# Graph-convolution stage: steps regrouped between turns on all engines, turns written out

### What is the reference?

```python
x = x + _L0_gnn_ref(_layernorm(x), adj, ...)
x = x + _L0_ffn_ref(_layernorm(x), ...)       # its rows come back in expert order, times prob
x = x + _L1_gnn_ref(_layernorm(x), adj, W, b)
x = x + _L1_ffn_ref(_layernorm(x), ...)

def _L1_gnn_ref(x, adj_hat, W, b):
    diag = jnp.diagonal(adj_hat, axis1=-2, axis2=-1)
    d = adj_hat.sum(axis=-1) - diag
    d_inv_sqrt = jnp.power(d, -0.5)
    dad = d_inv_sqrt[:, :, None] * adj_hat * d_inv_sqrt[:, None, :]
    h = jnp.einsum('bnd,od->bno', x, W) + b
    return jnp.einsum('bnm,bmo->bno', dad, h)
```

### Which lines change?

It regroups the steps between turns and their order within a turn, on every engine. A group's steps are spread over seven turns (offsets +3 to -4 on GpSimd and VectorE), where they took five before. `C_HH`, `C_HL` and the `rs` and `nb` tiles of both norms get two buffers, with waits one group looser. All turns are written out as straight code with constant addresses.

```diff
-            NORM[k] = dict(st=..., mv=..., ve=..., rs=c.take(PER), nb=c.take(PER))
+            shared = dict(st=c.take(PER, 6), mv=c.take(PER, 2), ve=c.take(PER))
+            for j in range(2):
+                NORM[f"{k}{j}"] = dict(shared, rs=c.take(PER), nb=c.take(PER))
-        C_HH = c.take(PER, D, dt=F16)
-        C_HL = c.take(PER, D, dt=F16)
+        C_HH = [c.take(PER, D, dt=F16) for _ in range(2)]
+        C_HL = [c.take(PER, D, dt=F16) for _ in range(2)]
...
 GpSimd
-            for n in range(GROUPS + 3):
-                if 3 <= n:
-                    ln_power(Group(0, n - 3), "E", E)
-                if n < GROUPS:
-                    ln_power(Group(0, n), "C", C)
-                if n + 2 < GROUPS:
-                    c_gather(Group(0, n + 2))
+            for n in range(-2, GROUPS + 3):
+                g = Group(0, n)
+                if g.plus(3).live() and g.plus(3).n > 1:
+                    c_gather(g.plus(3))
+                if g.plus(2).live():
+                    ln_power(g.plus(2), f"C{g.parity}", C)
+                if g.plus(-2).live():
+                    ln_power(g.plus(-2), f"E{g.parity}", E)
...
 ScalarE
             def c_h_hi(g):
-                reached(act, C["y"], g.n)
+                reached(act, C["y"], g.n - 1)
...
             def c_body(g):
-                if g.plus(-1).live():
-                    c_h_hi(g.plus(-1))
+                if g.plus(1).live():
+                    c_norm(g.plus(1))
                 if g.live():
-                    c_x_hi(g)
+                    c_h_hi(g)
+                if g.plus(-3).live():
+                    e_norm(g.plus(-3))
+                if g.plus(1).live():
+                    c_x_hi(g.plus(1))
                 if g.plus(-3).live():
                     e_x_hi(g.plus(-3))
-                if g.plus(-2).live():
-                    e_norm(g.plus(-2))
-                if g.plus(1).live():
-                    c_norm(g.plus(1))
-
-            c_norm(Group(0, 0))
-            over_groups(act, c_body, 5, 3)
+
+            for n in range(-1, GROUPS + 3):
+                c_body(Group(0, n))
...
 VectorE
             def c_hlo(g):
-                reached(dve, C["y"], g.n)
+                reached(dve, C["y"], g.n - 1)
...
             def e_stats(g):
-                reached(dve, E["xn"], g.n)
+                reached(dve, E["xn"], g.n - 1)
...
             def c_body(g):
+                if g.live():
+                    c_xlo(g)
+                if g.plus(-1).live():
+                    c_hlo(g.plus(-1))
+                if g.plus(-3).live():
+                    ln_shift(f"E{g.plus(-3).parity}", g.n - 2, E)
+                if g.plus(-4).live():
+                    e_xlo(g.plus(-4))
+                if g.plus(2).live():
+                    c_add(g.plus(2))
+                    c_stats(g.plus(2))
                 if g.plus(-2).live():
                     c_out(g.plus(-2))
                     e_stats(g.plus(-2))
-                if g.plus(-1).live():
-                    c_hlo(g.plus(-1))
-                if g.plus(1).live():
-                    c_add(g.plus(1))
-                    c_stats(g.plus(1))
-                if g.live():
-                    c_xlo(g)
-                if g.plus(-2).live():
-                    ln_shift("E", g.n - 1, E)
-                if g.plus(-3).live():
-                    e_xlo(g.plus(-3))
-                if g.plus(1).live():
-                    ln_shift("C", g.n + 2, C)
+                if g.plus(2).live():
+                    ln_shift(f"C{g.parity}", g.n + 3, C)
...
-            over_groups(dve, c_body, 5, 3)
+            for n in range(-2, GROUPS + 4):
+                c_body(Group(0, n))
...
 TensorE
             def c_body(g):
-                if g.plus(-3).live():
-                    e_transpose(g.plus(-3))
-                if g.live():
-                    c_transpose(g)
                 if g.live():
                     c_hidden(g)
                 if g.plus(-1).live():
                     c_neighbours(g.plus(-1))
+                if g.plus(1).live():
+                    c_transpose(g.plus(1))
+                if g.plus(-3).live():
+                    e_transpose(g.plus(-3))
...
-            over_groups(pe, c_body, 5, 3)
+            for n in range(-1, GROUPS + 3):
+                c_body(Group(0, n))
```

More of the change, by code:

```diff
@@ L289, in build @@
         for k in ("C", "E"):
-            NORM[k] = dict(st=c.take(PER, 6), mv=c.take(PER, 2), ve=c.take(PER), rs=c.take(PER), nb=c.take(PER))
+            shared = dict(st=c.take(PER, 6), mv=c.take(PER, 2), ve=c.take(PER))
+            for j in range(2):
+                NORM[f"{k}{j}"] = dict(shared, rs=c.take(PER), nb=c.take(PER))
         C_Y = [c.take(PER, D) for _ in range(2)]
@@ L630, in _ @@
             pool.wait_ge(T["places"], 1)
-            c_gather(Group(0, 0))
-            c_gather(Group(0, 1))
-            for n in range(GROUPS + 3):
-                if 3 <= n:
-                    ln_power(Group(0, n - 3), "E", E)
-                if n < GROUPS:
-                    ln_power(Group(0, n), "C", C)
-                if n + 2 < GROUPS:
-                    c_gather(Group(0, n + 2))
+            for n in range(2):
+                c_gather(Group(0, n))
+            for n in range(-2, GROUPS + 3):
[6 more added lines that the diff above has]
+                    ln_power(g.plus(-2), f"E{g.parity}", E)
             pool.wait_ge(R["go"], 1)
@@ L833, in c_norm @@
                 reached(act, C["xT"], g.n)
-                ln_normalise(lambda t: C_XN[:, t], tile_of(X, g), "C", g.n + 1, C)
+                ln_normalise(lambda t: C_XN[:, t], tile_of(X, g), f"C{g.parity}", g.n + 1, C)
             def c_x_hi(g):
@@ L843, in c_h_hi @@
                 act.wait_ge(C["dis"], 1)
-                reached(act, C["y"], g.n)
+                reached(act, C["y"], g.n - 1)
                 for t in range(PER):
-                    nc.scalar.activation(C_HH[:, t], PS[:, 2 + 3 * g.parity, t * D:(t + 1) * D], ACT.Copy, scale=C_DIS[:, bass.ds(g.n * PER + t, 1)]).then_inc(C["h_hi"], 1)
+                    nc.scalar.activation(C_HH[g.parity][:, t], PS[:, 2 + 3 * g.parity, t * D:(t + 1) * D], ACT.Copy, scale=C_DIS[:, bass.ds(g.n * PER + t, 1)]).then_inc(C["h_hi"], 1)
             def e_norm(g):
                 reached(act, E["mean"], g.n - 1)
-                ln_normalise(lambda t: E_XN[g.parity][:, t], tile_of(X, g), "E", g.n + 1, E)
+                ln_normalise(lambda t: E_XN[g.parity][:, t], tile_of(X, g), f"E{g.parity}", g.n + 1, E)
             def e_x_hi(g):
@@ L1213, in c_add @@
                 dve.wait_ge(gathered[g.parity], (g.half + 1) * PER * 16)
-                reached(dve, C["xn"], g.n)
                 for t in range(PER):
@@ L1221, in c_stats @@
                 dve.drain()
-                ln_stats(g, "C", C)
+                reached(dve, C["xn"], g.n - 1)
+                ln_stats(g, f"C{g.parity}", C)
             def c_xlo(g):
@@ L1230, in c_hlo @@
                 dve.wait_ge(C["h_hi"], g.n * PER + PER)
-                reached(dve, C["y"], g.n)
+                reached(dve, C["y"], g.n - 1)
                 for t in range(PER):
-                    last = nc.vector.scalar_tensor_tensor(C_HL[:, t], PS[:, 2 + 3 * g.parity, t * D:(t + 1) * D], C_DIS[:, bass.ds(g.n * PER + t, 1)], C_HH[:, t], ALU.mult, ALU.subtract)
+                    last = nc.vector.scalar_tensor_tensor(C_HL[g.parity][:, t], PS[:, 2 + 3 * g.parity, t * D:(t + 1) * D], C_DIS[:, bass.ds(g.n * PER + t, 1)], C_HH[g.parity][:, t], ALU.mult, ALU.subtract)
                 last.then_inc(C["h_lo"], 1)
@@ L1245, in e_stats @@
             def e_stats(g):
-                dve.wait_ge(T["prob"], 1)
                 dve.wait_ge(C["x3"], g.n + 1)
-                reached(dve, E["xn"], g.n)
-                ln_stats(g, "E", E)
+                reached(dve, E["xn"], g.n - 1)
+                ln_stats(g, f"E{g.parity}", E)
             def e_xlo(g):
@@ L1259, in c_body @@
                     e_stats(g.plus(-2))
-                if g.plus(-1).live():
-                    c_hlo(g.plus(-1))
-                if g.plus(1).live():
-                    c_add(g.plus(1))
-                    c_stats(g.plus(1))
-                if g.live():
-                    c_xlo(g)
-                if g.plus(-2).live():
-                    ln_shift("E", g.n - 1, E)
-                if g.plus(-3).live():
-                    e_xlo(g.plus(-3))
-                if g.plus(1).live():
-                    ln_shift("C", g.n + 2, C)
+                if g.plus(2).live():
+                    ln_shift(f"C{g.parity}", g.n + 3, C)
             dve.wait_ge(A["dis"], GROUPS)
             nc.vector.tensor_scalar(C_DIS, DIS[:], UNSCALE, None, ALU.mult).then_inc(C["dis"], 1)
-            c_add(g0)
-            c_stats(g0)
-            ln_shift("C", 1, C)
-            over_groups(dve, c_body, 5, 3)
+            for n in range(-2, GROUPS + 4):
+                c_body(Group(0, n))
             dve.wait_ge(E["mean"], GROUPS)
```

(2 more changed lines are left out.)

### What does the profiler show before the change?

The page is one execution under the profiler, slowest core; times in us unless marked ns, Lnnn a source line. Parts: engine busy times, 40 slices in busy tenths (PEclk is TensorE's granted clock), DMA queues, the critical chain, the costliest instruction groups (busy, mean ns, idle before and its releaser), DMA issues. The chain is left out here.

```text
span 976.0 us, 25377 instructions
## 1 busy us (share of the span) xinstructions
PE 760.9 (78%) x8231; PEld 571.4 (59%) x8231; DVE 576.0 (59%) x1894; ACT 517.6 (53%) x1075; POOL 380.2 (39%) x408
## 2 busy tenths in 40 slices
PE   2899999994998998579999625655557498878882
PEld 1566666662675766436666414544446388878882
DVE  4788888875243343446555346666665466676662
ACT  2677777776345445167877424444445245445452
POOL 4566666641245445400000075545431014444444
PEclk9999999996578678579999955555555599999997
DMA  3811111000000000146766511100000377788881
GB/s 95 213 34 32 32 32 32 16 2 22 11 23 33 22 22 33 54 154 220 253 230 228 180 41 28 28 22 22 22 11 1 130 274 285 287 306 306 300 308 50
DMA packets 99695, 107.18 MB, mean 110 GB/s; under 512 B 18444, under 2 KB 63412, under 8 KB 99640
## 3 DMA queue, kind: packets, MB, share of 16 engines
q1 hardware_dynamic: 94576, 97.28, 29.3%
q0 software_dynamic: 4096, 8.40, 2.9%
q10 hardware_dynamic: 968, 0.79, 0.3%
HBM read 20.71 MB, written 14.16 MB: 36 GB/s over the span
## 5 line engine op out<-in xcount | busy, mean ns | idle before, releaser
L553 POOL TENSOR_TENSOR WORK<-WORK,NEGH 128x4 f32<-128x4 f32 (+1 forms) x144 | 115.9, 808 | 297.6 <-DVE WORK L955 221.2
L625 POOL DMA_INDIRECT WORK<-rows_out,POS x64 | 61.7, 963 | 164.6 <-DMA rows_out<-XN 147.1
L762 ACT ACTIVATE WORK<-X,WORK 128x128 f32 (+1 forms) x128 | 51.3, 480 | 80.2 <-DVE WORK L971 80.2
L895 ACT ACTIVATE PS<-PS 128x512 f32<-128x512 f32 x64 | 37.8, 590 | 89.9 <-PE PS L1403 89.9
L1186 DVE TENSOR_TENSOR XN<-XN 128x512 f16<-128x512 f32 x72 | 49.8, 692 | 55.5 <-ACT XN L816 55.5
L1503 PE MATMUL PS<-SLOT,WORK 128*128 128x8 f32 x512 | 78.6, 295 | 3.7 <-ACT WORK L779 3.7
L1503 PEld LDWEIGHTS PS<-SLOT,WORK 128*128 128x128 f32 x512 | 77.2, 242 | 5.3 <-ACT WORK L779 5.3
L1401 PE MATMUL PS<-WORK,FW1H 128*128 128x512 f16 x136 | 63.5, 467 | 17.3 <-ACT WORK L779 8.3
L611 POOL DMA_INDIRECT rows_in<-XN,POS x64 | 62.4, 975 | 27.2 <-issue 17.2
L1600 PE MATMUL PS<-BROW,ONE 2*128 2x128 f16 x64 | 18.1, 283 | 69.7 <-DVE WORK L1227 69.7
L1653 PE MATMUL PS<-CHOSEN,EBIAS 128*128 (+1 forms) x192 | 42.9, 279 | 32.5 <-DMA WEXP<-WEXP 25.3
(11 more groups left out here) (291 smaller groups left out, 2797.2 us busy)
## 6 DMA issues: line engine op xcount, KB each, us to landing
WEXP<-WEXP SPq DMA_DIRECT2D x96, 256.0 KB, 2.4
WORK<-WEXP SPq DMA_DIRECT2D x72, 288.0 KB, 2.5
WORK<-WEXP SPq DMA_DIRECT2D x48, 256.0 KB, 2.4
SLOT<-WEXP SPq DMA_DIRECT2D x48, 256.0 KB, 2.5
XN<-rows_in SPq DMA_DIRECT2D x72, 64.0 KB, 1.8
rows_out<-XN SPq DMA_DIRECT2D x18, 256.0 KB, 2.9
X<-x SPq DMA_DIRECT2D x16, 256.0 KB, 2.8
out<-WORK SPq DMA_DIRECT2D x16, 256.0 KB, 2.5
```

The source lines that it names most:

```text
L553: nc.gpsimd.tensor_tensor(dst, src, NEGH[:, 0:k], ALU.pow).then_inc(s_out, 1)
L625: nc.gpsimd.indirect_dma_start(out=C_Y[g.parity][:, t], out_offset=None, in_=ROWS_OUT[:, :], in_offset=bass.IndirectOffsetOnAxis(ap=POS[:, ...
L762: last = nc.scalar.activation(dst(t), src(t), ACT.Identity, bias=NORM[k]["nb"][:, t:t + 1], scale=NORM[k]["rs"][:, t:t + 1])
```

### How fast was the old version?

| what | value |
|---|---|
| median of 3 runs | 982.56 us (979.95 to 986.19) |
| the profiled execution | 978.12 us, span in the trace 976.0 us |
| TensorE busy, whole span | 760.9 us (78%) |
| VectorE busy, whole span | 576.0 us (59%) |
| ScalarE busy, whole span | 517.6 us (53%) |
| GpSimd busy, whole span | 380.2 us (39%) |
| from 565 to 760 us, per 15 us: TensorE busy | 4.82 to 11.16 us |
| same stretch: VectorE busy | 7.16 to 10.72 us |
| same stretch: granted TensorE clock | 0.50 to 0.61 of full speed |

### What was predicted before the run?

The stage was taken as bound by TensorE and VectorE waiting for each other, not by an engine; 39 us gained in turns, less 5 to 7 us for filling, net about 33: 982.6 - 33 = 950 us, range 937 to 967.

### Faster or slower?

Faster: a run takes 5.4% less time than it did.

The changed kernel takes 927.22 us in the median of four runs (923.86 to 934.45) against 982.01 us before; the ratio is 0.946, 95% interval 0.943 to 0.950. The profiled execution took 923.86 us. A ratio here compares fast executions alone: of the ten of the old order written out, three counted as slow, the profiled one among them.

What follows compares the result with a forecast made beforehand.

Steps and rivals of the forecast that it cites:

- the ring: In the output stage, TensorE and VectorE wait for each other each turn, 4.8 and 3.5 us; the change breaks this.
- the filling: Before the first output, one more gather, sum and statistics from the deeper pipeline: 5 to 7 us given back.
- 15 turns of 8.3 us each: Steady turns of the stage fall from 10.9 to 8.3 us, 15 times: 39 us gained.
- a longer ring: From one product with W to the next, at half clock; sets the turn, not VectorE, at about 8.3 us.
- handing over: Handing over within the path from one product with W to the next: some 0.4 us of its 8.3 us.
- the lower end of the range: Whole kernel near 937 us, were VectorE the only limit on the stage's turns.
- VectorE's floor: VectorE's time per turn of the stage without its wait for TensorE's adjacency product: 10.9 - 3.5 = 7.4 us.
- The feared way out: ScalarE or GpSimd arrives last, turns stay near 10.9 us, about 990 us; slower by over 1% got 0.04.

### Why the time fell by more than was forecast

**The main cause.** Before, TensorE and VectorE waited for each other in every turn: VectorE sat 3.5 us until the product with the adjacency was done, TensorE 4.8 us until VectorE had written the low half of the normalised x. The new order takes both from a turn earlier, and two buffers for the halves of the product with W let ScalarE and VectorE write a group's halves before TensorE has read those of the group before. A full turn, between 11.1 and 11.9 us before, fell to 7.64 us, and the stage, from VectorE's scaling of `DIS` to its copy of the means, from 203.6 to 152.4 us. With the new order and the buffers but the loop put back, the stage took 158.0 us: so 45.6 of the stage's 51.2 us are the order's and the buffers', 5.6 us the writing out's. The buffers are part of it: with the new order written out but single buffers for those halves the stage took 168.9 us in one execution, 16.5 us more than with two. The second buffers of the small norm tiles were not taken back alone.

**Right: the ring, and that breaking it is worth most.** I said that no engine bound the stage, but these two waits did, and that the new order would end them. VectorE's waits for the product with the adjacency came to 35.2 us in a stretch of 106 us before; in a stretch of 105 us after, none is left among its listed waits, and they come to 5.9 us in all.

**About right: the filling.** I priced the deeper pipeline at 5 to 7 us given back, for one more gather, sum and statistics ahead of the first output. From the opening of the stage to the first output step it takes 36.7 us instead of 31.8: 4.9 us.

**Wrong: 15 turns of 8.3 us each.** This is the step that failed: the sum put 15 x (10.9 - 8.3) = 39 us for the turns, which gained 56.2 us. It went wrong twice, in what sets a full turn and in the last four turns.

**The first fault: that a longer ring, not VectorE, sets the turn, at 8.3 us.** I summed the ring from one product with W over its high half, the second norm, transposes and means to the next product, all at half clock: 2.65 + 1.14 + 1.6 + 2.5 us, and 0.4 us for handing over. Here it is in the changed kernel (L1600 opens the product with W, ScalarE's L765 is the norm, L1483 are the transposes, L1618 the means):

```profile
612.26 1.06 PE L1483 MATMUL PS<-IDENT,WORK 128*128 128x128 f32 x4
613.93 1.12 PE L1483 MATMUL PS<-IDENT,WORK 128*128 128x128 f32 x4 [0.62 <-ACT WORK L765]
614.84 1.71 PE L1618 MATMUL PS<-HALVES,WORK 128*128 128x2 f32 x8
616.48 0.28 PE L1600 MATMUL PS<-BROW,ONE 2*128 2x128 f16 x1
...
620.19 1.65 ACT L765 ACTIVATE WORK<-X,WORK 128x128 f32<-128x128 f32 x4
620.21 1.06 PE L1483 MATMUL PS<-IDENT,WORK 128*128 128x128 f32 x4
...
621.89 1.11 PE L1483 MATMUL PS<-IDENT,WORK 128*128 128x128 f32 x4 [0.62 <-ACT WORK L765]
...
624.43 0.28 PE L1600 MATMUL PS<-BROW,ONE 2*128 2x128 f16 x1
...
628.16 1.02 PE L1483 MATMUL PS<-IDENT,WORK 128*128 128x128 f32 x4
629.85 0.66 PE L1483 MATMUL PS<-IDENT,WORK 128*128 128x128 f32 x4 [0.67 <-ACT WORK L765]
630.34 0.95 PE L1618 MATMUL PS<-HALVES,WORK 128*128 128x2 f32 x8
...
634.68 1.06 PE L1483 MATMUL PS<-IDENT,WORK 128*128 128x128 f32 x4
```

At half clock the ring is 624.43 - 616.48 = 7.95 us, not 8.3. Product and high half take 3.71 us to the norm at 620.19 (forecast 3.79), the norm 1.70 us to 621.89 (1.6), transposes and means 2.54 us (2.5): the work was priced well, but the 0.4 us for handing over came to under 0.1 us. And the clock did not stay at half. In the turn from 628.16 the second transposes take 0.66 us instead of 1.12 and the means 0.95 instead of 1.71, and TensorE's turn is 6.52 us. The windows of the changed kernel (us; busy us of TensorE, its weight loads, VectorE, ScalarE and GpSimd, each with its instructions; then the granted clock as a share of full speed, the share of the DMA engines, GB/s) show the lower of the two clock levels (0.50) through a turn at half clock, and the higher one for part of that faster turn; in each of the two turns before it, TensorE was busy 7.33 of 7.95 us:

```profile
612.26:620.21 7.95, 7.33 (x46) 5.86 (x45) 7.61 (x38) 5.31 (x16) 6.40 (x7) 0.50 0.16 40
628.16:634.68 6.52, 5.71 (x47) 4.55 (x45) 6.29 (x28) 5.29 (x16) 5.15 (x5) 0.76 0.11 30
...
630.00:645.00 15.00, 12.34 (x91) 9.64 (x91) 14.32 (x68) 10.95 (x29) 11.91 (x13) 0.69 0.13 36
645.00:660.00 15.00, 14.10 (x87) 11.15 (x85) 14.32 (x68) 9.87 (x27) 11.90 (x13) 0.51 0.14 37
```

VectorE is busy 14.3 of 15 us in both of the last two, so the clock made no difference to it. Its own list, 7.64 us, sets the turn; TensorE falls 0.3 us behind in a turn at half clock and catches up in a faster one. Had the clock stayed at half, the ring would have set 7.95 us; that would have cost 11 x 0.31 = 3.4 us in the full turns, by my estimate. That VectorE set the turn is shown by taking 0.78 us a turn off its list: half of the full turns went to 7.15 us, where GpSimd's list, 7.15 us, became the limit. That the ring stands close behind is shown by the single buffers, which put the product with the adjacency into it: turns of 8.1 to 9.3 us, and VectorE waiting again.

**The second fault: fifteen equal turns.** I set an average of 10.9 us, which before already held two short turns at the end (8.7 and 5.3 us), against 8.3 us for a full turn, fifteen times. After, the first eleven intervals average 7.62 us and the last four, in which the steps for new groups run out one after another, 5.86 us. Against 8.3 us that is 11 x 0.68 = 7.5 us and 4 x 2.44 = 9.8 us more than forecast: together 17.3 us, and the short turns are the larger part. The turns gained 56.2 us instead of 39; with the filling (4.9 us) the stage gained 51.2 us instead of 33. The same fault is in the lower end of the range, 937 us, which took VectorE's 7.4 us for all fifteen turns.

**Left out: the loop.** The sum had no term for writing the turns out. The trace before held it: written-out turns at its head took 11.08 us, turns in the loop mostly 11.5 to 11.6. These are output steps of VectorE, the first in a written-out turn, the others in the loop:

```profile
598.42 1.13 DVE L1242 SCALAR_TENSOR_TENSOR X<-PS,DIS,X 128x128 f32<-128x128 f32 x4 [3.35 <-PE PS L1403]
...
667.43 1.12 DVE L1242 SCALAR_TENSOR_TENSOR X<-PS,DIS,X 128x128 f32 x4 [3.53 <-PE PS L1403]
...
678.97 1.12 DVE L1242 SCALAR_TENSOR_TENSOR X<-PS,DIS,X 128x128 f32 x4 [3.51 <-PE PS L1403]
```

I put VectorE's floor at 10.9 - 3.5 = 7.4 us, an average turn less the wait of a full one. By full turns it is 11.08 - 3.35 = 7.7 us written out and 678.97 - 667.43 - 3.51 = 8.0 us looped, and the new order then took 7.64 us written out and 8.0 to 8.35 us looped. Written out alone, the old order was at 0.994 of the time before, with a stage 5.4 us shorter. The Trainium skill, page "Runtime: NRT & Kernel Launch", section "Instruction fetch mechanics", says that a taken branch can break the sequential fetching of instructions ahead and that kernels prefer full unrolling; no run here separates a jump from the register work of the loop.

**The feared way out.** I feared most that GpSimd, with a power behind four gathers, or ScalarE would arrive last and hold the turn near 10.9 us. GpSimd's list is indeed close, 7.15 us of a 7.64 us turn, but its powers arrive in time: VectorE waited for them 1.4 us in all from 585 to 690 us, and for ScalarE 4.5 us, all of it in the last, short turns.

**What stays open.** The stage explains 51.2 us of the 53.9 us between the two profiled spans; the rest, -9.9 us ahead of the stage and +7.2 us behind it, is in code that did not change. Of the -9.9 us, 6.9 lie in one stretch between 243 and 404 us, TensorE's products with `SLOT` (L1503), which took 151.4 us instead of 158.3 at a granted clock of 0.75 instead of 0.72. The run with less work on VectorE has the changed kernel's code up to the stage; it took 158.2 us for that stretch, at 0.72, and reached the stage at 554.9 us, not 545.7. So the shift ahead need not come from the change; what moves the clock between executions was not tested, and neither was why that run's median of four is 7.5 us above the changed kernel's with a shorter stage.

### What carries over to other kernels?

Where two engines each wait for the other in every turn, look for the ring of steps between them and move a step of each engine so that it takes its input from a turn earlier; moving it on one engine alone can lengthen the turn (12.9 instead of 11.5 us here, in one execution). After such a break, price each engine's whole list for a turn and each ring that is left, take the longest, and price the filling and the draining turns by themselves. A second buffer counts when it takes a product out of the ring that is left: here taking it back cost 16.5 of the stage's 51 us.

### What did the runs show of the hardware?

- Turns written out were 0.4 to 0.7 us shorter than looped ones for the most part, on the old order (11.08 against 11.5 to 11.6 us) and the new one (7.64 against 8.0 to 8.35 us, with one wait more in the looped turn).
- Four gathers and two small powers take GpSimd 7.15 us: about 1 us for each, and 0.2 to 0.3 us of issue ahead of a gather.
- Unchanged code outside the stage took 769.7 to 784.6 us in seven profiled executions, more scatter than the smaller effects here; 6.9 us of it went with the granted clock of one stretch (0.75 against 0.72).
